# Where the bias of two recurrences is added: by ScalarE into PSUM in the first, by a 128-row product in the second

### What does this kernel compute?

```python
# first recurrence, "rnn"
xw = einsum('ntd,dh->nth', x, Wx) + b
next_h = tanh(xw_t + prev_h @ Wh)
# second recurrence, "leaky", started from cond_1024
gate = sigmoid(h @ Wh.T + z_t @ Wz.T + b)
h_new = tanh(h * (1 - alpha) + gate * z_t)
```

### Which lines change?

In the first recurrence the bias products, the two-row tile and the small DMA that filled it are gone. ScalarE writes the scaled bias (one value for each partition and block) into a PSUM bank before the input products accumulate there: bank 0 after the last step of a chunk, bank 1 after the first step of the next. Four full products on `w1` at the start (`mark`) touch all four banks once, so that later products accumulate. In the second recurrence `b2` and `ones16` get 128 rows (the 126 further rows of `b2` are zero), and so do the bias products of its rough steps. VectorE's first signal `x_ready` of the second recurrence is given ahead of the wait for `zeroed`.

```diff
-            brow, bs = sb("brow", [1, D]), sb("bs", [1, D])
-            b_lo, b2 = sb("b_lo", [1, D], F16), sb("b2", [2, D], F16)
+            bias = sb("bias", [P, KD])
...
-                    nc.gpsimd.memset(ones16[:], 2.0 ** 10).then_inc(zeroed, 1)
                     nc.gpsimd.memset(h_hi[:], 0.0).then_inc(zeroed, 1)
-                    pool.wait_ge(b_lo_ready, 1)
-                    pool.dma_start(b2[1:2, :], b_lo[:]).then_inc(b_ready, 16)
...
+                def mark(w):
+                    for i in range(2):
+                        for pair in (slice(0, 2), slice(2, 4)):
+                            nc.tensor.matmul(acc[i][:, pair, :], w[:, 0, 0:P], w[:, 0, :], start=True, stop=True).then_inc(marked, 1)
...
                     gate_rows(cond, w1)
+                    mark(w1)
                     pe.wait_ge(row_out, 1)
                     gate_turns()
...
+                    if gate and m % 2 == 0:
+                        pe.wait_ge(bias_set, q * 2 + m // 2 + 1)
...
-                            nc.tensor.matmul(acc[p][:, m, :], w[:, k, cols], x[p][:, k, :], start=(m % 2 == 0 and k == 0 and x is x_hi and w is wx_hi),
-                                             stop=False, skip_group_check=True)
-                    mm = nc.tensor.matmul(acc[p][:, m, :], b2[:, cols], ones16[:], start=False, stop=False, skip_group_check=True)
+                            mm = nc.tensor.matmul(acc[p][:, m, :], w[:, k, cols], x[p][:, k, :],
+                                                  start=(not gate and m % 2 == 0 and k == 0 and x is x_hi and w is wx_hi), stop=False, skip_group_check=True)
+                    if not gate:
+                        mm = nc.tensor.matmul(acc[p][:, m, :], b2[:, cols], ones16, start=False, stop=False, skip_group_check=True)
...
+                def set_bias(p, bank):
+                    pair = slice(2 * bank, 2 * bank + 2)
+                    nc.scalar.activation(acc[p][:, pair, :], bias[:, pair].unsqueeze(2).broadcast_to([P, 2, CW]), ACT.Copy).then_inc(bias_set, 1)
+
+                def all_read(q, s):
+                    act.wait_ge(hi_ready, (s + 1) * parts)
+                    if not rough_chunk(q):
+                        act.wait_ge(h32_ready, (s - ROUGH * CHUNK_STEPS + 1) * parts)
...
                     nc.scalar.activation(wr_hi[:], wraw[:, 0], ACT.Copy, scale=scale[:, 0:1]).then_inc(wr_hi_ready, 1)
+                    act.wait_ge(b_ready, 1)
+                    act.wait_ge(marked, 4)
+                    for i in range(2):
+                        for bank in range(2):
+                            set_bias((i + WARM) % 2, bank)
                     act.wait_ge(wx_in, 16)
...
+                        if gate and j == 0 and not (isinstance(q, int) and q == 0):
+                            all_read(q, s)
+                            set_bias(1 - p, 1)
+                        if gate and j == CHUNK_STEPS - 1:
+                            all_read(q, s + 1)
+                            set_bias(p, 0)
...
-                dve.wait_ge(zeroed, 3 if gate else 1)
+                else:
+                    dve.sem_inc(x_ready, KD)
+                dve.wait_ge(zeroed, 2 if gate else 1)
                 if gate:
                     link(nc.vector.tensor_copy(h_hi[:, :, 0:BATCH], cond[:]))
-                else:
-                    dve.sem_inc(x_ready, KD)
...
-            "ones16": g16[0:2, MATRIX + STATE:MATRIX + STATE + CW],
+            "ones16": g16[:, MATRIX + STATE:MATRIX + STATE + CW],
...
+                    nc.gpsimd.memset(b2[:], 0.0).then_inc(b_zeroed, 1)
...
-                "b2": sm("b2", [2, D], F16)
+                "b2": sm("b2", [P, D], F16)
```

More of the change, by code:

```diff
@@ L77, in scan_layer @@
             wr_hi, wr_lo, wx_hi, wx_lo, b2, inv_scale, decay = (ready[n] for n in ("wr_hi", "wr_lo", "wx_hi", "wx_lo", "b2", "inv_scale", "decay"))
-        ones16 = sb("ones16", [2, CW], F16) if gate else ready["ones16"]
         mx = sb("mx", [P, 4])
@@ L86, in scan_layer @@
         if leaky:
-            hd = ready["hd"]
+            hd, ones16 = ready["hd"], ready["ones16"]
             gt, gz, arg = sb("gt", [P, KD, LANES]), sb("gz", [P, KD, LANES]), sb("arg", [P, KD, LANES])
@@ L110, in scan_layer @@
         wr_hi_ready, wx_hi_ready, wr_ready, wx_ready = sem("wr_hi_ready"), sem("wx_hi_ready"), sem("wr_ready"), sem("wx_ready")
-        b_lo_ready, b_ready, h0_ready = sem("b_lo_ready"), sem("b_ready"), sem("h0_ready")
+        b_ready, bias_set, marked, h0_ready = sem("b_ready"), sem("bias_set"), sem("marked"), sem("h0_ready")
         x_hi_ready, x_ready, bulk_done = sem("x_hi_ready"), sem("x_ready"), sem("bulk_done")
@@ L177, in _ @@
                     sp.dma_start(w2[:], gate["w2"]).then_inc(w2_in, 16)
-                    sp.dma_start(brow[:], src["b"]).then_inc(b_in, 16)
+                    sp.dma_start(bias[:], src["b"]).then_inc(b_in, 16)
                     sp.dma_start(wraw[:, 1], src["wx"]).then_inc(wx_in, 16)
@@ L315, in warm_round @@
                         pe.wait_ge(wx_hi_ready, 1)
-                        pe.wait_ge(b_ready, 16)
-                        pe.wait_ge(zeroed, 2)
                     for m in range(KD):
@@ L485, in _ @@
                     dve.wait_ge(b_in, 16)
-                    link(nc.vector.tensor_scalar(bs[:], brow[:], scale[0:1, 0:1], 2.0 ** -10, ALU.mult, ALU.mult))
-                    link(nc.vector.tensor_copy(b2[0:1, :], bs[:]))
-                    nc.vector.tensor_tensor(b_lo[:], bs[:], b2[0:1, :], ALU.subtract).then_inc(b_lo_ready, 1)
+                    nc.vector.tensor_scalar(bias[:], bias[:], scale[:, 0:1], None, ALU.mult).then_inc(b_ready, 1)
                     dve.wait_ge(lt_mm, 1)
@@ L772, in shared_part @@
             wr_raw, wx_raw = (stage[q % 2][:].rearrange("p (k n) -> p k n", k=KD) for q in (LOADED, LOADED + 1))
-            b_in, wr_hi_ready, wx_hi_ready, b_lo_ready, split_done = (sem(n) for n in ("b_in", "wr_hi_ready", "wx_hi_ready", "b_lo_ready", "split_done"))
+            b_in, b_zeroed, wr_hi_ready, wx_hi_ready, b_lo_ready, split_done = (sem(n) for n in ("b_in", "b_zeroed", "wr_hi_ready", "wx_hi_ready", "b_lo_ready", "split_done"))
             acc = psum("acc", [P, KD, LANES])
@@ L1400, in scan_scale @@
                         link(nc.vector.tensor_scalar(brow[:], brow[:], lk_scale[0:1, 0:1], 2.0 ** -10, ALU.mult, ALU.mult))
+                        dve.wait_ge(b_zeroed, 1)
                         link(nc.vector.tensor_copy(b2[0:1, :], brow[:]))
@@ L1715, in build @@
                 "ids": sm("ids", [P, TILES], I32), "token_of": sm("token_of", [P, SLOT_TILES], I32), "owner": sm("owner", [1, SLOT_TILES], I32),
-                "brow": sm("brow", [1, D]), "b_lo": sm("b_lo", [1, D], F16), "b2": sm("b2", [2, D], F16), "decay": sm("decay", [P, KD]),
+                "brow": sm("brow", [1, D]), "b_lo": sm("b_lo", [1, D], F16), "b2": sm("b2", [P, D], F16), "decay": sm("decay", [P, KD]),
                 "lk_scale": sm("lk_scale", [P, 1]), "lk_inv": sm("lk_inv", [P, 1]), "lk_mx": sm("lk_mx", [P, 4]),
@@ L1764, in layout @@
         "w2": rows(a["L0_cond_W2"].T), "b2": column(a["L0_cond_b2"]),
-        "l1_wx": rows(a["L1_cond_Wx"]), "l1_wr": rows(a["L1_cond_Wh"]), "l1_b": a["L1_cond_b"].reshape(1, D),
+        "l1_wx": rows(a["L1_cond_Wx"]), "l1_wr": rows(a["L1_cond_Wh"]), "l1_b": column(a["L1_cond_b"]),
         "l3_wr": rows(w3[:, :D].T), "l3_wx": rows(w3[:, D:].T), "l3_b": a["L3_cond_b"].reshape(1, D),
```

### Where does the old version spend its time?

One profiled execution on the slowest core, in us unless ns is written; L12 is line 12 of the kernel. 1 busy time (PEld: TensorE's weight loads), 2 busy tenths in 40 slices (PEclk: granted clock), 3 DMA queues, 4 the chain that ended last, 5 costly groups with the idle time before them and its releaser, 6 DMA issues. The chain is left out here.

```text
span 2091.2 us, 45751 instructions
## 1 busy us (share of the span) xinstructions
PE 2022.4 (97%) x18404; PEld 1208.5 (58%) x18404; DVE 1049.8 (50%) x2186; ACT 749.8 (36%) x1584; POOL 197.8 (9%) x212
## 2 busy tenths in 40 slices
PE   7999979999999998999999999999999999999997
PEld 4999964444444443444444444444455555998886
DVE  5466646644774545111111156453654643677777
ACT  3333335423121333344444444221222222555554
POOL 0000000000065000211111121020110100000000
PEclk9999999999999999999999999999999999999999
DMA  7023327775352322998999865230230341001001
GB/s 284 3 102 120 120 90 196 231 173 139 121 183 100 141 101 103 235 204 208 202 201 205 177 209 182 78 129 11 87 101 16 98 148 68 3 3 42 40 40 43
DMA packets 250257, 258.04 MB, mean 123 GB/s; under 512 B 194312, under 2 KB 201614, under 8 KB 243440
## 3 DMA queue, kind: packets, MB, share of 16 engines
q1 hardware_dynamic: 237152, 220.27, 36.1%
q0 software_dynamic: 12944, 35.51, 6.1%
HBM read 153.67 MB, written 56.43 MB: 100 GB/s over the span
## 5 line engine op out<-in xcount | busy, mean ns | idle before, releaser
L974 PE MATMUL sh_p<-xh,arena 128*128 128x512 f16 x2048 | 611.7, 380 | 12.0 <-DVE xl L1224 7.5
L974 PE MATMUL sh_p<-xl,arena 128*128 128x512 f16 x1024 | 389.4, 380 | 0.0
L974 PEld LDWEIGHTS sh_p<-xh,arena 128*128 128x128 f16 x2048 | 200.7, 98 | 256.0 <-issue 14.1
L989 PE MATMUL sh_p<-sh_h_hi,arena 128*128 128x512 f16 x1024 | 305.6, 380 | 0.0
L1144 ACT ACTIVATE sh_sig<-sh_p,fac 128x512 f32<-128x512 f32 x128 | 87.9, 687 | 368.4 <-PE sh_p L974 364.6
L1632 PE MATMUL ro_pf<-arena,ro_xt 128*128 x852 | 197.7, 382 | 13.2 <-DMA ro_xt<-xh 11.5
L1688 DVE SCALAR_TENSOR_TENSOR ro_hs<-xres,fac,ro_hs 128x512 f16<-128x512 f32 x71 | 53.3, 751 | 309.9 <-ACT ro_hs L1675 305.4
L1463 DVE SCALAR_TENSOR_TENSOR sh_half_h<-sh_sig,sh_p 128x512 f32<-128x512 f32 x128 | 87.8, 686 | 220.9 <-ACT sh_sig L1144 220.8
L1150 ACT CAST sh_h_hi<-sh_full_h 128x512 f16<-128x512 f32 x128 | 79.1, 618 | 329.8 <-DVE sh_full_h L1466 329.8
L1632 PE MATMUL ro_py<-arena,ro_ht 128*128 x852 | 195.3, 379 | 0.7 <-DMA ro_ht<-ro_hs 0.7
L989 PE MATMUL sh_p<-sh_h_lo,arena 128*128 128x512 f16 x512 | 194.8, 381 | 0.0
(11 more groups left out here) (277 smaller groups left out, 3116.9 us busy)
## 6 DMA issues: line engine op xcount, KB each, us to landing
stage<-in_shared_w SPq DMA_DIRECT2D x29, 768.0 KB, 4.6
routed_rows<-xres SPq DMA_DIRECT2D x71, 256.0 KB, 2.5
stage<-in_norms_r SPq DMA_DIRECT2D x16, 1024.0 KB, 4.8
stage<-in_routed_w SPq DMA_DIRECT2D x16, 1024.0 KB, 4.8
stage<-in_norms SPq DMA_DIRECT2D x14, 1024.0 KB, 4.9
arena<-x SPq DMA_DIRECT2D x12, 1024.0 KB, 5.5
rnn_xs<-in_x SPq DMA_DIRECT2D x8, 1024.0 KB, 18.0
x<-xres SPq DMA_DIRECT2D x16, 512.0 KB, 2.7
```

The costliest lines, as they stand in the source:

```text
L974: mm = nc.tensor.matmul(p1[u % P1][:], arena[:, w:w + P], x[slot(gl)][:, :, k, :], start=(j == 0), stop=(j == 3 * KD - 1))
L989: mm = nc.tensor.matmul(p2[m][:], arena[:, w:w + P], h[n % 2][:], start=(i == 0 and j == 0), stop=(i == HID - 1 and j == 2))
```

### What were the times without the change?

| what | value |
|---|---|
| median of 3 runs | 2096.21 us |
| the profiled execution's own time | 2092.99 us |
| its span | 2091.2 us |
| granted TensorE clock, mean | 0.988 |
| TensorE busy | 2022.4 us, 97% |
| VectorE busy | 1049.8 us, 50% |
| ScalarE busy | 749.8 us, 36% |
| bias products of the first recurrence, L265 | 88, mean 285 ns |
| bias products of the second recurrence, L265 | 92, mean 279 ns |
| bias products in the rough steps of the second, L1040 | 112, median 188 ns |
| first input product of the first recurrence starts at | 26.26 us |
| four fp32 products of 512 columns in the start, L221, second layer of the gate | 3.59 us |
| a ScalarE activation of 128x512 from PSUM, L1144, mean | 687 ns |
| TensorE's idle time before L279 in the second recurrence, released by ScalarE | 4.1 us |

### What happened to the run time?

The edit saved 1.8% of the run time.

The changed kernel takes 2058.83 us (median of 8 runs, 2056.58 to 2060.15), the kernel before 2095.06 us in the same runs (8 runs, 2092.46 to 2100.49). The ratio is 0.9822, with a 95% interval of 0.9811 to 0.9833: 36 us less. Two further executions of the changed kernel took 2056.01 us (the profiled one) and 2065.49 us; the median of all ten is 2058.8 us. The prediction said 2061 us, range 2046 to 2077.

What follows compares the result with a forecast made beforehand. TensorE, 97% busy where the change acts, was taken to set the pace. The terms -22.8 - 5.5 - 10 - 0.3 + 4 sum to -35 us, so 2061 us, range 2046 to 2077.

Steps and rivals of the forecast that it cites:

- A fine step of the first recurrence gives 0.30 us: First recurrence: without the bias product each of 76 fine steps loses 0.30 us, 22.8 us in all.
- ScalarE's two writes a chunk have room: First recurrence: two bias writes a chunk, about 0.7 us each, fit because the next tanh is over 2 us away.
- The two rows, not the type, cost the excess: Bias products: the excess of 0.09 us at each side comes from two rows, not from the number type.
- The stretch with the 28 rough steps: Rough steps of the second recurrence: with 128 rows each saves 0.2 us, 5.5 us in all.
- The second recurrence gains about 10 us, as the tanh chain bounds it at 0.1 to 0.15 us a step: 92 leaky steps: 18 us possible, but TensorE then waits for ScalarE and VectorE; one step a chunk already waits for x_lo.
- The earlier signal gives 0.3 us: Second recurrence: VectorE's first x_ready, given ahead of the wait for zeroed, saves 0.3 us.
- The start pays 4 us: Kernel start: four fp32 products ahead of the gate's transposes and four bias writes ahead of wx_hi cost about 4 us.
- The term that was missed: First recurrence's 12 rough steps: bound by the tanh, delayed by the writes at chunk ends, counted as nothing.

### Why was the prediction right, and where several of its terms were not?

The main cause of the 36 us: a bias product on two rows, standing between products on 128 rows, held TensorE's queue for 0.09 us more on each side than the same product on 128 rows. Measured by itself: with nothing changed but the rows (128 in both recurrences and in the rough steps, the further ones zeroed by GpSimd), the kernel took 2067.59 us against 2096.93, 29 of the 36 us. ScalarE's writes add the rest. They take the product itself (0.12 us) out of the first recurrence, whose fine steps are 7.6 us shorter than with 128 rows, and the start gives 2.7 us of that back.

- The Trainium skill's page "TensorEngine Tiling (Array Packing)", section "Key Properties", says that a change of the tiling mode drains TensorE. The traces fit this and give a price: distances between starts around the product were 0.21 us with two rows and 0.12 us with 128, for fp32r as for f16 neighbours, and four two-row products in a row paid it once on each side. That a product on two rows is such a change is shown by no run; they show the row count alone, and only 2 and 128 rows were tried.
- "A fine step of the first recurrence gives 0.30 us": right. State product follows input product after 0.12 us, not 0.42, and the step is 2.99 us, where it was 3.28. The term was given as 76 steps and 22.8 us; it was 21.7 us, because the last chunk's four steps issue no input product: of the 88 bias products 4 are ahead of the steps, 12 in rough steps and 72 in fine ones, and 72 x 0.30 = 21.6.
- "ScalarE's two writes a chunk have room": right in fine steps (an engine write of 0.60 us, no wait of TensorE behind it). In the rough steps they do delay the next step: at 38.83 us TensorE waits 0.30 us for x_hi, at 44.70 us 0.96 us for x_lo (the high and low part of x). The two steps took 1.54 and 3.11 us, where they took 1.23 and 2.47 with a 128-row product in place of the writes, so the writes cost about 1 us there.
- "The two rows, not the type, cost the excess": right, and this was the step that carried the forecast for the rest. The stretch with the 28 rough steps lost 5.7 us (5.5 forecast).
- "The second recurrence gains about 10 us, as the tanh chain bounds it at 0.1 to 0.15 us a step": too small, it gained 12.8 us. The bound was read from one place, where the product started 0.15 us after its tanh. That was the tightest of its kind in the stage: in the kernel before the gap was 0.33 us in the warm-up steps and 0.22 to 0.23 us in the later ones, outside the one step a chunk that waits for x_lo, and about 0.05 us of it cannot be had. So three steps of four gave the full 0.2 us in the warm-up (a chunk went from 13.02 to 12.41 us), and the fourth, which waits for x_lo, gave nothing, as forecast. Only in the later chunks was the tanh chain the limit that was named (13.45 to about 12.95 us, with the product 0.05 to 0.06 us after the second tanh). The chain is now close everywhere: with the bias product left out altogether, the first pass over this recurrence was 4.3 us shorter, where 92 x 0.12 = 11 us were in the queue.
- "The earlier signal gives 0.3 us": right. The stretch from the last expert product to the first input product of the second recurrence went from 4.45 to 4.00 us, and it stayed at 4.5 and 4.4 us in the two kernels with more rows and the signal where it was.
- "The start pays 4 us": right. It paid 3.2 us in the profile of the changed kernel (29.42 against 26.26 us), and in two further kernels with the same start the first input product came at 30.28 and 30.30 us. Most of it is the marks' place: with the marks at the very start it came at 26.86 us in one kernel, and at 28.47 us in another, in which TensorE ran at 1.2 GHz in the gate's second layer (granted clock 0.5 from 18.4 to 21.8 us).
- The term that was missed: the first input products and rough steps were counted as nothing and gave 4.3 us (21.04 to 16.78 us). The step at the full clock went from 1.36 to 1.23 us; there the queue had been the limit (the state product started 0.18 us after its tanh), and only with the shorter queue does the tanh set the step (0.06 us), which the prediction took to be so from the start. Most of the rest is the clock: TensorE was at 1.2 GHz for 10.2 us around this stretch and is now for 6.8 us. This is not one lucky profile. With two rows in the first recurrence the low level lasted 10.2 and 13.7 us in two profiles, and the stretch took 21.0 and 21.6 us. In the six profiles without them it lasted at most 6.8 us. With the rows alone changed it was 6.8 us and the stretch took 16.74 us, so neither the marks nor ScalarE's writes are needed for it. How the rows could shorten the low level is open.
- The other term that was missed went the wrong way: +3.7 us between the last routed product and the first rough step. The zeroing of b2 on GpSimd (0.52 us) stands ahead of the gathers; TensorE's wait for a VectorE product behind the gathered rows grew from 1.3 to 3.4 us. With the zeroing moved behind the first gathers the stretch went from 294.2 to 291.0 us (290.5 before) and the whole took 2054.64 us.

So the time was forecast to about 2 us partly by luck: -4.3 us (first input products and rough steps) and -2.8 us (second recurrence) were left out on one side, +3.7 us (zeroing) and 1.1 us (four steps too many) on the other.

### What carries over to other kernels?

In this kernel a small matmul in a full queue did best with the row count of its neighbours, even though the further rows were zeros: it cost its own columns (0.12 us for 256) and not 0.3 us. Read what a product costs from the distances between starts, not from its duration, which was 0.28 us in both forms. Read how much room a wait leaves from many steps, not from one: the row that the forecast used had 0.15 us, most others 0.22 to 0.33. When a change needs a small preparation on an idle engine, look at what that engine issues next: half a microsecond ahead of a gather cost over 3 us two engines further on.

### What did the runs show of the hardware that was not expected?

- Product durations in the profile were nearly the same with 2 and with 128 rows (278 and 283 ns); only the starts of the neighbours showed the price of 0.09 us on each side. Four two-row products in a row paid 0.10 us on each side for all four.
- The second gather that GpSimd issues took 0.95 us of it where it started 0.07 us after VectorE's burst (the kernel before, and the one with the zeroing moved), and 1.98 us in all six traces with the zeroing ahead of it (0.12 to 0.13 us after the burst's start). Whether VectorE's work is the reason was not tested.
- Two 256-column products in one PSUM bank, both with the start flag, changed what later products without it do to the first one's columns: the kernel went over the first recurrence a second time (2282.39 us), and with the flag on the first of the two only, 2056.48 us. The Trainium skill's page "PSUM — Partial Sum Buffer", section "The four PSUM rules", says that the flag clears the accumulation bits of the whole bank, so that the next product on the first columns overwrites; the two runs agree.
